# Moving sums, one scaling and one power, and halving the last block, in a state-space layer with a ternary feed-forward

**Profile.** The page is one execution under the profiler, slowest core; times in us unless marked ns, Lnnn a source line. Parts: engine busy times, 40 slices in busy tenths (PEclk is TensorE's granted clock), DMA queues, the critical chain, the costliest instruction groups (busy, mean ns, idle before and its releaser), DMA issues.

```text
span 1061.8 us, 14737 instructions; the slowest of 8 cores (1052.0 to 1061.8 us)
## 1 busy us (share of the span) xinstructions
PE 945.1 (89%) x4336; PEld 413.3 (39%) x4336; DVE 740.5 (70%) x1212; ACT 607.8 (57%) x630; POOL 93.6 (9%) x169
## 2 busy tenths in 40 slices
PE   2878165589799999999999999999999999999995
PEld 0223022234344444444444444444444444444442
DVE  2866789859787778685858585858586858675500
ACT  1444888724454447575757565656566666666630
POOL 0222000100100010000000000000101010000000
PEclk9889588799899999999999999999999999999998
DMA  8999497521654443345352526271717171706051
GB/s 255 328 364 323 166 356 280 135 71 49 119 100 100 100 99 70 90 63 136 60 139 52 147 44 150 35 160 31 168 22 177 21 179 21 159 11 139 1 121 42
DMA packets 212967, 135.05 MB, mean 127 GB/s; under 512 B 191760, under 2 KB 191760, under 8 KB 212880
## 3 DMA queue, kind: packets, MB, share of 16 engines
q1 hardware_dynamic: 208416, 117.76, 44.5%
q0 software_dynamic: 4464, 16.25, 4.1%
HBM read 70.03 MB, written 16.25 MB: 81 GB/s over the span
## 4 chain that ended last, share of the span: by engine, by line
PE 79%; SPq 5%; ACT 4%; DVE 4%; DMA 3%; DVEq 2%; issue 1%; ACTq 1%; POOL 1%; POOLq 0%
PE pw L1259 40%; PE pw L1324 21%; PE pw L1215 5%; PE pr L1324 4%; PE pr L1215 3%; SPq L253 3%; ACT BIG L484 2%; ACT BIG L519 2%; DMA BIG<-w1t 2%; PE pu L1227 2%; PE py L1196 1%; DMA BIG<-BIG 1%; PE py L1197 1%; ACTq L486 1%; PE py L1237 1%
## 5 line engine op out<-in xcount | busy, mean ns | idle before, releaser
L1259 PE MATMUL pw<-BIG 128*128 128x512 fp8e4 x1984 | 442.6, 383 | 19.9 <-DVE BIG L958 8.6
L1259 PEld LDWEIGHTS pw<-BIG 128*128 128x128 bf16 x1984 | 192.7, 98 | 260.3 <-issue 36.3
L1324 PE MATMUL pw<-BIG 128*128 128x512 fp8e4 x1056 | 240.7, 379 | 2.5 <-DVE BIG L934 1.5
L889 DVE TENSOR_REDUCE sm<-BIG 128x1 f32<-128x1024 f32 x124 | 146.6, 1212 | 14.3 <-ACT BIG L535 10.3
L1324 PEld LDWEIGHTS pw<-BIG 128*128 128x128 f16 x1056 | 102.4, 98 | 129.6 <-issue 8.1
L684 ACT COPY BIG<-pw 128x512 f32<-128x512 f32 x132 | 77.0, 583 | 112.3 <-PE pw L1324 112.3
L623 ACT ACTIVATE BIG<-BIG,sm 128x4096 f16<-128x4096 f32 x28 | 106.2, 3794 | 42.0 <-DVE sm L910 42.0
L688 ACT ACTIVATE BIG<-BIG,sm 128x512 f32<-128x512 f32 x132 | 93.7, 719 | 50.5 <-DVE BIG L1063 50.5
L1063 DVE TENSOR_TENSOR BIG<-pw,BIG 128x512 f32<-128x512 f32 x88 | 60.6, 689 | 79.4 <-ACT BIG L684 50.4
L628 ACT ACTIVATE BIG<-BIG,sm 128x4096 bf16<-128x4096 f16 x28 | 103.8, 3708 | 2.5
L1215 PE MATMUL pw<-BIG 128*128 128x512 fp8e4 x384 | 91.4, 390 | 12.4 <-DVE BIG L958 9.7
(11 more groups left out here) (129 smaller groups left out, 847.1 us busy)
## 6 DMA issues: line engine op xcount, KB each, us to landing
BIG<-w2t SPq DMA_DIRECT2D x9, 2048.0 KB, 15.6
BIG<-xh SPq DMA_DIRECT2D x33, 512.0 KB, 18.1
BIG<-w1t SPq DMA_DIRECT2D x32, 512.0 KB, 17.1
BIG<-xo SPq DMA_DIRECT2D x31, 512.0 KB, 4.3
out<-BIG POOLq DMA_DIRECT2D x31, 512.0 KB, 5.1
BIG<-BIG SPq DMA_TRANSPOSE x90, 3.2
BIG<-winT SPq DMA_DIRECT2D x1, 256.0 KB, 8.5
BIG<-woutT SPq DMA_DIRECT2D x1, 256.0 KB, 10.5
```

The costliest lines, as they stand in the source:

```text
L889: v.tensor_reduce(am4[:, 4 * ((c + 1) % 2) + j:4 * ((c + 1) % 2) + j + 1], h_of(c)[:, j * 1024:(j + 1) * 1024], AX.X, ALU.max, apply_absol ...
L1259: i = t.matmul(po[:, d * 512:(d + 1) * 512], k2T_of(c)[:, 4 * w + n % 4, :], t2T[w][:, n % 4, d * 512:(d + 1) * 512], start=(n == 0), stop ...
L1324: m = t.matmul(bank, a[:, k, :], w[:, k, :], start=start and k == 0, stop=k == 3, skip_group_check=not start)
```

**Timings so far.**

| | us |
|---|---|
| median of 3 runs | 1062.97 (1062.75 to 1063.07) |
| the profiled execution | 1063.55 |
| its span on the slowest core (core 5) | 1061.8 |
| spans of the even cores | 1052.0 to 1053.4 |
| spans of the odd cores | 1060.9 to 1061.8 |
| TensorE busy (core 5) | 945.1 (89%) |
| VectorE busy | 740.5 (70%) |
| ScalarE busy | 607.8 (57%) |
| GpSimd busy | 93.6 (9%) |

**Task.**

```python
# layer: x (4, 8192, 1024); W_in (64, 1024), W_out (1024, 64); w1 (4096, 1024), w2 (1024, 4096)
def step(h, u_t):                       # linear scan over the tokens
    h = h * Abar + u_t * Bbar
    return (h, h * C_param)
def _quant_weight(w):                   # ternary, scaled by the mean absolute value
    s = jnp.clip(jnp.mean(jnp.abs(w)), EPS, None)
    return jnp.clip(jnp.round(w / s), -1.0, 1.0) * s
def _quant_act(x):                      # 8 bits, one scale for each token
    scale = 127.0 / jnp.clip(jnp.max(jnp.abs(x), axis=-1, keepdims=True), EPS, None)
    return jnp.clip(jnp.round(x * scale), -128.0, 127.0) / scale
x = x + scan(layernorm(x) @ W_in.T) @ W_out.T
h = gelu(bitlinear(layernorm(x), w1))
x = x + bitlinear(h, w2)
```

**Modification.** In an odd core's prefix ScalarE's sums over quarters 8 to 11 (w1's third tile) move from iterations 20 to 26 to iterations 26 to 32. GpSimd does one power whose result nobody reads, once the second threshold is there. ScalarE scales w2's tile 7 ahead of `xnorm(2)`; a wait for that tile's load stands ahead of it. VectorE adds block 0's result (`fin(0)`) ahead of `scan(2)`, and TensorE finishes `mm2(0)` before `mmu(2)` and splits `mm2(1)` elsewhere. The last block's second product is made in two halves of 512 columns, each added and stored by itself.

```diff
@@ -411,6 +411,9 @@
             inv1(1)
             inv2_(0)
             inv2_(1)
+
+            g.wait_ge(S["thr2"], 1)
+            g.tensor_tensor(s1(98), tu, nhalf, ALU.pow)
             inv1(2)
             inv1(3)
             inv2_(2)
@@ -443,10 +446,15 @@
                 if c1 + 2 < own:
                     inv2_(c1 + 2)
                 store(c0 - 2)
-            for c in range(own - 3, own):
+            for c in range(own - 3, own - 1):
                 store(c)
+            for d in range(2):
+                g.wait_ge(S["out"], own + d)
+                g.dma_start(out=out_d[own - 1, :, d * 512:(d + 1) * 512],
+                            in_=x_of(own - 1)[:, d * 512:(d + 1) * 512]).then_inc(
+                                S[f"od{(own - 1) % NX}"], 16)
             for i in range(NX):
-                g.wait_ge(S[f"od{i}"], 16 * len(range(i, own, NX)))
+                g.wait_ge(S[f"od{i}"], 16 * (len(range(i, own, NX)) + (i == (own - 1) % NX)))
 
         @block.gpsimd
         def _(g):
@@ -512,8 +520,10 @@
                         s.wait_ge(S["pG"], c - 1)
                     s.activation(pch[c % 2], ech[c % 2], AF.Copy, bias=0.0,
                                  scale=inv[c % 4]).then_inc(S["pP"], 1)
-                    if 4 <= c < 28 and c % 2 == 0:
+                    if 4 <= c < 20 and c % 2 == 0:
                         absum1q((c - 4) // 2)
+                    elif c >= 26 and c % 2 == 0:
+                        absum1q((c - 10) // 2)
 
             def floor_clip(which, w):
                 s.activation(wtile[w], wtile[w], AF.Relu, bias=tu, scale=cw)
@@ -612,8 +622,9 @@
             s.wait_ge(S["thr2"], 1)
             for w in (1, 2, 3, 5, 6):
                 floor_clip(2, w)
+            s.wait_ge(S["w7"], 80)
+            floor_clip(2, 7)
             xnorm(2)
-            floor_clip(2, 7)
             hbf(2)
             xnorm(3)
 
@@ -1016,8 +1027,8 @@
                 ternary(2, w, t2g)
                 if i == 4:
                     stats(2)
+            fin(0)
             scan(2)
-            fin(0)
             stats(3)
             mix(2)
             scan(3)
@@ -1172,8 +1183,14 @@
                 fin(c0 - 2)
                 if c1 + 2 < own:
                     xsums(q + 1)
-            for c in range(own - 3, own):
+            for c in range(own - 3, own - 1):
                 fin(c)
+            po = pout if (own - 1) % 2 else pout2
+            for d in range(2):
+                half = x_of(own - 1)[:, d * 512:(d + 1) * 512]
+                v.wait_ge(S["mm2"], own + d)
+                v.scalar_tensor_tensor(half, po[:, d * 512:(d + 1) * 512], a2_of(own - 1), half,
+                                       op0=ALU.mult, op1=ALU.add).then_inc(S["out"], 1)
 
         @block.vector
         def _(v):
@@ -1286,13 +1303,13 @@
             mm1(0)
             mm1(1)
             total(2)
-            mm2(0, 0, 24)
+            mm2(0)
             mmu(2)
-            mm2(0, 24, 32)
+            mm2(1, 0, 4)
             mmy(2)
-            mm2(1, 0, 24)
+            mm2(1, 4, 28)
             mmu(3)
-            mm2(1, 24, 32)
+            mm2(1, 28, 32)
             mmy(3)
             mm1(2)
             mmu(4)
@@ -1415,7 +1432,16 @@
                 mm2(late, 16, 32)
                 mm2(c1 - 2)
             mm2(own - 2)
-            mm2(own - 1)
+
+            t.wait_ge(S[f"hT{(own - 1) % 2}"], hT_count(own - 1))
+            t.wait_ge(S["out"], own - 2)
+            po = pout if (own - 1) % 2 else pout2
+            for d in range(2):
+                for n in range(32):
+                    i = t.matmul(po[:, d * 512:(d + 1) * 512], k2T_of(own - 1)[:, n, :],
+                                 t2T[n // 4][:, n % 4, d * 512:(d + 1) * 512],
+                                 start=(n == 0), stop=(n == 31))
+                i.then_inc(S["mm2"], 1)
 
         @block.tensor
         def _(t):
```

**Forecast.** TensorE bounds the long, unchanged stretch of blocks; the change acts on three stretches where it waits. 1.7 + 2.7 + 1.0 = 5.4 us off 1062.97 gave 1057.5 us, range 1053.8 to 1060.2.

**Effect.** The edit saved 0.57% of the run time.

The changed kernel takes 1057.69 us (median of 5 runs, 1055.54 to 1058.98) against 1063.07 us (5 runs, 1062.75 to 1064.2): 0.9943 of the time before, 95% interval 0.9927 to 0.9959, that is 5.4 us less. The profiled execution took 1055.63 us, one of the two fastest. Its page is of core 3, an odd core as before; the odd cores' spans are 1051.3 to 1053.8 us, the even ones' 1047.8 to 1052.4.

What follows compares the result with a forecast made beforehand.

Steps and rivals of the forecast that it cites:

- Prefix: Odd cores' prefix: moving four of ScalarE's sums removes its wait for w1's third tile; about 1.7 us of 3 stay.
- ScalarE's wait of 6.96 us: Prefix: the wait for w1's third tile goes, but not all counts, since the last prefix block only landed at 91.17 us.
- the carried sums: Prefix: after the last block's statistics, power, scaling and matmuls they would come at 96.2 us, against 99.41 before.
- the quarter sum moved behind the last scaling: Prefix: the last quarter sum, 1.3 us, would stand between the last scaling and the normalizing.
- Block 2: Start of block 2: scaling w2's last tile first, less the four weight groups moved there, gains about 2.7 us.
- block 2's projection: Start of block 2: GpSimd held up by 2.3 us, so normalizing and projection come about 2 us later, at 219.1.
- block 1's second product: Start of block 2: now behind block 2's projection, it would start near 220.2 us instead of 224.06.
- VectorE's wait of 5.73 us: Start of block 2: the wait goes, and VectorE's last pass ends near 214.2 us instead of 219.7.
- the matmuls moved ahead of the scan: Start of block 2: four weight groups moved there are taken off, leaving a gain of about 2.7 us.
- Idle power: GpSimd before block 2: should bring nothing, as the 4.74 us power waited for VectorE; if it removed 4.2 us, 1055 us.
- End: End of the program: a halved last addition and half as much stored gain 1.0 us together.
- The addition: End of the program: the last addition halves, from 1.28 to 0.69 us.

**Why the prediction was right.**

The time fell from 1063.07 to 1057.69 us; 1057.5 was forecast. The main cause is that two stages at the start of the program became shorter on the odd cores, which are the slowest: the first threshold (the mean that w1's tiles wait for) comes 34.92 us behind the arrival of the last prefix block instead of 37.58, and block 2's first product 49.30 us behind the second threshold (w2's) instead of 52.45. With only the four sums moved in the prefix the kernel took 1061.61 us against 1063.61 on the same chip (2.0 less), with only the start of block 2 changed 1061.42 (2.2 less). The end is 1.3 us shorter in the trace; it was not run alone. Together 5.5, against 5.4 measured (interval 4.4 to 7.8, from the ratio).

- **Prefix, forecast 1.7 us; 2.0 by time, 2.4 to 2.7 by trace.** The forecast took ScalarE's wait of 6.96 us for w1's third tile as mostly worthless, since the last prefix block lands near 91 us whatever ScalarE does. That held: in the changed kernel VectorE waits for this transfer, and only the part behind its arrival became shorter. Two terms were off. The forecast had the carried sums 5.0 us behind the arrival (91.17 to 96.2, though the durations it lists add up to 4.4) and took them to come about 3 us sooner; they come 5.74 behind it instead of 8.24, 2.5 sooner, because TensorE, which before worked off prefix blocks without a break to 99.3 us, now waits for the last one (1.26 us idle ahead of it). And the quarter sum moved behind the last scaling was priced at its full 1.3 us; it runs while TensorE does the last block's matmuls and cost about 0.2: between the slowest cores of the two profiled executions the threshold comes 2.3 us sooner behind the arrival (35.18, before 37.48).
- **Block 2, forecast 2.7 us; 2.2 by time, 2.4 to 3.2 by trace.** The forecast put block 2's projection 31.65 us behind the second threshold (219.1 - 187.45) and the start of block 1's second product 32.75 behind it (220.2 - 187.45); the changed kernel shows 31.72 and 32.26. Scaling w2's last tile first removes VectorE's wait of 5.73 us, but the removed wait is not the gain: VectorE's passes now run without a break, the GpSimd operation behind the power is held by a further pass (2.38 us instead of 0.27), and block 2's normalizing comes later against the threshold than before. From the earlier start of block 1's second product (3.86 us) the forecast took off 1.2 for the matmuls moved ahead of the scan, without a row for it; between the same two cores more was lost, 2.3: that product starts 4.35 us sooner behind the threshold, block 2's first product 2.07 (49.66, before 51.73).
- **The new order is what makes it pay.** With the tile scaled first but TensorE's and VectorE's old orders, the kernel took 1063.50 us, the time of the kernel before: the gains of the prefix and of the end were there, but block 2's first product came 2.2 us later behind the threshold than before the change (54.61). TensorE waited 6.93 us for the projection's input with work behind it that was ready, and did that work at a granted clock of 0.50 to 0.66. The forecast had this order in its sum, but had not said that without it most of the rest is lost.
- **Idle power, forecast nothing; nothing measured.** Without it the changed kernel took 1058.64 us (0.9955 of the kernel before, 0.9941 to 0.9968; with it 0.9943, 0.9927 to 0.9959). The reason given, that the long power waits for VectorE and not for a cold GpSimd, is shown: the idle power, after 69 us of idleness, took 0.55 us, block 2's own 19 us later 4.75 us (without the idle power 4.75 too) beside VectorE's passes over 128x4096 tiles, ending 0.04 us after the second; with the statistics moved behind these passes the same power took 0.55.
- **End, forecast 1.0 us; 1.3 by trace.** From the last addition's start to the end 10.86 us became 9.58. The addition fell from 1.28 to 0.75 us (0.69 forecast), and 256 KB instead of 512 KB were still to be stored.

On GpSimd's wait the Trainium skill has a rule: its page "SBUF — State Buffer", section "Who interferes with whom", says that VectorE in a 2-port mode and GpSimd contend for a shared pair of ports, which the first to issue holds for its whole instruction while the other is blocked. The traces here agree in part: GpSimd's two stretched operations end 0.04 and 0.14 us after one of VectorE's passes, but the power stayed held through a second pass that VectorE began after it. In which mode these passes ran no trace here shows.

That the median came out 0.2 us from the forecast is partly luck. On the trace each of the three terms was too small (1.7, 2.7 and 1.0 forecast; 2.7, 3.2 and 1.3 measured, 7.1 together), and the time of the slowest core gave 5.4 all the same. About half a us of the difference is seen: the slowest odd core takes 1.5 us longer than the mean of the odd cores in the changed kernel's five executions, 1.1 in 26 of the kernel before. The rest is not accounted for. In the profiled executions the mean span of the odd cores fell by 8.4 us, of which 1.2 is an earlier arrival of the last prefix block that is not shown to come from the change (with the sums moved alone it came 0.75 later).

**What to carry to other kernels.**

A removed wait is worth what the next wait on the same chain leaves: ask of every stall which transfer or which held engine stands right behind it, and put that into the sum. When work is moved ahead on one engine, move the order of the engine that consumes it too; here the tile scaled first with the old orders lengthened the start of block 2 by 2.2 us against the kernel before. A tiny operation that takes many times its usual duration should be laid beside the other engines' operations before it is taken for a cold start.

**What the runs showed of the hardware that was not expected.**

A GpSimd power on 128x1 elements was held across two passes of VectorE in a row, 4.75 us instead of 0.55, although VectorE paused 0.16 us between them; the profile shows the wait as the operation's own duration, not as idle time of GpSimd.

After 6.93 us without work TensorE did its next 16 matmuls in 5.42 us at a granted clock of 0.50 to 0.66, 1.8 us more than at full clock. That is not the wait's doing alone: the clock was at 0.50 before the wait began (207 to 209 us; the 8 matmuls ahead of it took 2.86 us), and in the changed kernel 8 matmuls behind a wait of only 2.76 us took 3.31 us, where 8 at full clock take 1.90.
